# Four of sixteen expert half-products moved, and position rows by two rounded products, in a fused transformer block

### Which function is being tuned?

```python
emb = concat([cls, patches @ W + b], axis=1) + pos_emb          # 64 x 37 x 256
h = concat([emb, txt], axis=1)                                  # 64 x 69 x 256
h = h + attention(layernorm(h), W_Q, W_K, W_V) @ W_O.T
xt = layernorm(h)
gates = softmax of the two largest of xt @ w_gate.T, 0 elsewhere
h = h + sum(gates[:, e:e+1] * ((xt @ w_in[e].T) @ w_out[e].T) for e in range(8))
```

### Which lines change?

Four of the half-products leave their place. The first and the second stand around the last turn of the embedding, ahead of the first projections; groups 0, 13 and 14 have none; the loop over groups 1 to 12 takes numbers 2 to 13, the last group takes number 14, and number 15 follows the first two output projections, ahead of the first turned tile of the last stage. The position rows (57 rows: 2 x 19 positions and 19 times the bias) are rounded to a high part and a remainder, and each tile's rows are picked by a 57 x 128 slice of a 0/1 matrix, in two products that follow the six patch products of the tile. The loads of x come ahead of the position rows and of the 0/1 matrix, which ScalarE rounds at the start. The embedding loop of TensorE is written out.

```diff
-            sp.dma_start(posb_s[:], posb).then_inc(w_in_sem, 16)
-            sp.dma_start(sel_s[:], sel).then_inc(w_in_sem, 16)
             load_x(0)
+            sp.dma_start(pos_raw[:], posb.rearrange("k t d -> (k t) d")).then_inc(pos_in, 16)
+            sp.dma_start(sel_raw[:], sel).then_inc(pos_in, 16)
...
+            def position(dst, tile, start):
+                rows = sel_s[:, tile, :]
+                mm(dst, rows, pos_hi[:], start=start, stop=False)
+                return mm(dst, rows, pos_lo[:], start=False, stop=True)
...
-                    mm(dst, sel_s[:, 0, :], position(n * 2 + j), start=True, stop=False)
                     for c in range(KP):
-                        last = mm(dst, xs[:, 2 * slot + j, c, :], wp[:, c, :], start=False, stop=c == KP - 1)
+                        mm(dst, xs[:, 2 * slot + j, c, :], wp[:, c, :], start=c == 0, stop=False)
+                    if isinstance(n, int) and n == 0:
+                        pe.wait_ge(pos_ready, 2)
+                    last = position(dst, n * 2 + j, False)
...
-            with pe.Fori(1, ROUNDS) as r:
+            for r in range(1, ROUNDS):
...
-            turn(QUADS - 1, (B,))
...
+            expert((0, 0, 0))
+            turn(QUADS - 1, (B,))
+            pe.wait_ge(me_done, 1)
+            expert((1, 0, 1))
...
-            with engine.Fori(0, (GROUPS - 2) // 2) as r:
-                group(r * 2 + 1, 1, r)
-                group(r * 2 + 2, 0, r + 1)
+            with engine.Fori(0, MERGE_PAIRS) as r:
+                group(r * 2 + 1, 1, (r * 2 + 2, r + 1, 0))
+                group(r * 2 + 2, 0, (r * 2 + 3, r + 1, 1))
+            group(GROUPS - 3, 1, None)
+            group(GROUPS - 2, 0, None)
...
-            group(0, 0, 0)
+            group(0, 0, None)
             group_pairs(pe, group)
-            group(GROUPS - 1, 1, E - 1, last_group=True)
+            group(GROUPS - 1, 1, (2 * E - 2, E - 1, 0), last_group=True)
...
             out_projection(0, 0)
             out_projection(1, 1)
+            pe.wait_ge(me_done, 2 * E - 1)
+            expert((2 * E - 1, E - 1, 1))
             turn_mid(0, 0)
             gate(0, 0)
             gate_is_out(0)
+            pe.wait_ge(me_done, 2 * E)
             turn_gate(0)
...
+            act.wait_ge(pos_in, 32)
+            copy(pos_hi[:], pos_raw[:]).then_inc(pos_hi_ready, 1)
+            copy(sel_s[:], sel_raw[:]).then_inc(pos_ready, 1)
...
+            dve.wait_ge(pos_hi_ready, 1)
+            tt(out=pos_lo[:], in0=pos_raw[:], in1=pos_hi[:], op=ALU.subtract).then_inc(pos_ready, 1)
```

More of the change, by code:

```diff
@@ L30 @@
 XSLOT = 6
+NPOS = 3 * (PATCH_TILES + 1)
 SP1 = S + 1
@@ L39 @@
 EXPERT_STEP = 0
+MERGE_PAIRS = GROUPS // 2 - 2
 PAIRW = 3 * HD
@@ L87, in fusion_block @@
         psum = ctx.enter_context(nc.psum_tensor("psum", [P, 8, 512], F32))
-        w_in_sem = sem("patch_weights_in")
+        w_in_sem, pos_in = sem("patch_weights_in"), sem("positions_in")
+        pos_hi_ready, pos_ready = sem("pos_hi_ready"), sem("pos_ready")
         c_in = sem("constants_in")
@@ L132, in fusion_block @@
         wp = early.enter_context(nc.sbuf_tensor("wp", [P, KP, D], F32))
-        posb_s = early.enter_context(nc.sbuf_tensor("posb_s", [3, PATCH_TILES + 1, D], F32))
-        sel_s = early.enter_context(nc.sbuf_tensor("sel_s", [3, 2, P], F32))
+        pos_raw = early.enter_context(nc.sbuf_tensor("pos_raw", [NPOS, D], F32))
+        pos_hi = early.enter_context(nc.sbuf_tensor("pos_hi", [NPOS, D], F32R))
+        pos_lo = early.enter_context(nc.sbuf_tensor("pos_lo", [NPOS, D], F32R))
+        sel_raw = early.enter_context(nc.sbuf_tensor("sel_raw", [NPOS, PATCH_TILES + 1, P], F32))
+        sel_s = early.enter_context(nc.sbuf_tensor("sel_s", [NPOS, PATCH_TILES + 1, P], F32R))
         raw_qkv = early.enter_context(nc.sbuf_tensor("raw_qkv", [P, DC, 3 * D], F32))
@@ L226, in projection_bank, with last_bank_free @@
             return psum[:, step, :] if isinstance(g, int) and g == 0 else M
-        def last_bank_free(pe, g, kind, step, last_group=False):
+        def last_bank_free(pe, g, kind, step, merge, last_group=False):
             order = []
             for at in range(STEPS):
-                if at == EXPERT_STEP:
+                if at == EXPERT_STEP and merge is not None:
                     order.append(("expert", at))
@@ L244, in last_bank_free @@
             if kind == "expert":
-                pe.wait_ge(me_done, g + 1)
+                pe.wait_ge(me_done, merge[0] + 1)
             else:
@@ L385, in turn @@
                 last.then_inc(normed_used, 1)
-            pe.wait_ge(w_in_sem, 48)
-            mm(psum[:, CLASS_BANK, 0:D], sel_s[:, 1, :], position(PATCH_TILES), start=True, stop=True
-               ).then_inc(class_ready, 1)
+            pe.wait_ge(w_in_sem, 16)
             for n in range(PB):
@@ L393, in _ @@
                 if n == 0:
+                    position(psum[:, CLASS_BANK, 0:D], PATCH_TILES, True).then_inc(class_ready, 1)
                     pe.wait_ge(c_in, 80)
@@ L478, in turn_denominators, with expert @@
                 nc.tensor.transpose(psum[:, O_BANK, P:P + S], rden[:, c, :], ident[0:S, 0:S]).then_inc(pv_ready, 1)
-            def expert(e, mc):
+            def expert(merge):
+                _, e, mc = merge
                 pe.wait_ge(exp_in, e * 32 + 32)
@@ L486, in expert, with group @@
                 last.then_inc(me_ready, 1)
-            def group(g, par, e, last_group=False):
+            def group(g, par, merge, last_group=False):
                 for step in range(STEPS):
@@ L496, in group @@
                         scores(par if nxt else 1 - par, nxt, s + 1)
-                    if step == EXPERT_STEP:
-                        last_bank_free(pe, g, "expert", step, last_group)
-                        expert(e, par)
+                    if step == EXPERT_STEP and merge is not None:
+                        last_bank_free(pe, g, "expert", step, merge, last_group)
+                        expert(merge)
                     begun = not (isinstance(g, int) and g == 0 and step == 0)
@@ L506, in group @@
                     if not last_group:
-                        last_bank_free(pe, g, "proj", step)
+                        last_bank_free(pe, g, "proj", step, merge)
                         misc(g + 1, step)
@@ L515, in _ @@
             for step in range(STEPS):
+                if step == STEPS - 1:
+                    pe.wait_ge(me_done, 2)
                 misc(0, step)
@@ L527, in _ @@
             pe.wait_ge(on_ready, GROUPS * STEPS)
-            pe.wait_ge(me_done, GROUPS)
             def out_projection(i, j, rows=P):
@@ L636, in turned, with expert @@
                 last.then_inc(feat_ready, 1)
+            def expert(merge):
+                k, e, half = merge
+                act.wait_ge(me_ready, k + 1)
+                copy(me_slice(me_hi, e, half), M[:, 0:D]).then_inc(me_hi_done, 1)
             def turned_whole(n):
@@ L705, in turned_probs, with next_columns, group @@
                 copy(pt[:, c, :, 0:S].rearrange("p (b h) q -> p b h q", b=2), pt_banks()).then_inc(pt_done, 1)
[L707 to L711, removed]
+            def next_columns(g):
+                after(act, proj_ready, g * STEPS + (3 * DC))
+                copy(xg_hi[:], group_columns(g + 1)).then_inc(xs_hi, 1)
+            def group(g, par, merge, last_group=False):
                 for step in range(STEPS):
@@ L716, in group @@
                         exponentials((step + 1) % STEPS, s + 1)
[L717 to L724, removed]
+                    fresh = step == 0 and not (last_group or isinstance(g, int) and g == 0)
+                    if step == EXPERT_STEP and merge is not None:
+                        shifted_exponentials((step + 1) % STEPS, s + 1)
+                        if fresh:
+                            next_columns(g)
+                        expert(merge)
                         turned_probs(step, s)
@@ L805, in pair3 @@
                       ahead=None if last_pair else columns(feat_tb, 1))
-            act.wait_ge(me_done, GROUPS)
             act.wait_ge(on_ready, GROUPS * STEPS)
@@ L967, in normalised, with expert @@
                 last.then_inc(done, 1)
+            def expert(merge):
+                k, e, half = merge
+                dve.wait_ge(me_hi_done, k + 1)
+                tt(out=me_slice(me_lo, e, half), in0=M[:, 0:D], in1=me_slice(me_hi, e, half), op=ALU.subtract
+                   ).then_inc(me_done, 1)
             def norm1(n, others=(P, P)):
@@ L1055, in group @@
                         tt(out=xg_lo[:], in0=group_columns(g + 1), in1=xg_hi[:], op=ALU.subtract).then_inc(xs_lo, 1)
-                    if step == EXPERT_STEP:
-                        expert(g, e, par)
+                    if step == EXPERT_STEP and merge is not None:
+                        expert(merge)
                     if not (isinstance(g, int) and g == 0 and step == 0):
@@ L1206, in constants @@
         right[S + 3 + n] = part
```

(6 more changed lines are left out.)

### What did one profiled run look like?

The page is one execution under the profiler, slowest core; times in us unless marked ns, Lnnn a source line. Parts: engine busy times, 40 slices in busy tenths (PEclk is TensorE's granted clock), DMA queues, the critical chain, the costliest instruction groups (busy, mean ns, idle before and its releaser), DMA issues.

```text
span 822.5 us, 21967 instructions
## 1 busy us (share of the span) xinstructions
PE 759.3 (92%) x6803; PEld 575.6 (70%) x6803; DVE 608.4 (74%) x1811; ACT 464.3 (56%) x1398; POOL 398.7 (48%) x640
## 2 busy tenths in 40 slices
PE   5999699999999999999999999969999999999997
PEld 3777577767766776677667767647777777777774
DVE  0554377787778777877787778646888888888884
ACT  0443366676667666756675666534555555555553
POOL 0200244454445444544454445413777677676776
PEclk9999699999999999999999999757999999999999
DMA  9630002002011020020010200000000000000000
GB/s 293 249 115 0 2 2 104 2 2 102 0 41 61 0 102 0 0 102 0 23 79 0 102 0 0 1 1 4 18 19 19 19 15 18 20 20 17 15 20 24
DMA packets 13663, 33.09 MB, mean 40 GB/s; under 512 B 2159, under 2 KB 8818, under 8 KB 11581
## 3 DMA queue, kind: packets, MB, share of 16 engines
q1 hardware_dynamic: 13632, 32.70, 11.8%
HBM read 28.17 MB, written 4.52 MB: 40 GB/s over the span
## 4 chain that ended last, share of the span: by engine, by line
PE 28%; issue 24%; DVE 23%; POOL 12%; ACT 9%; DVEq 2%; DMA 1%; POOLq 0%; ACTq 0%; SPq 0%
PE psum L484 7%; PE psum L373 6%; POOL kbd_hi L845 5%; POOL kbd_lo L845 5%; DVE rowmax L1014 3%; PE psum L355 3%; DVE gtmp L1132 3%; ACT probs L690 2%; PE psum L357 2%; PE psum L356 2%; ACT pt L615 2%; DVE hid L1145 2%; PE psum L446 2%; ACT probs L699 2%; DVE stats L936 1%
## 5 line engine op out<-in xcount | busy, mean ns | idle before, releaser
L690 ACT ACTIVATE probs<-psum,rowmax 69x69 f32<-69x69 f32 x512 | 119.5, 312 | 110.1 <-DVE rowmax L1014 110.1
L864 POOL TENSOR_TENSOR rden<-recip,unit 69x128 f32<-69x128 f32 x128 | 51.2, 400 | 236.4 <-DVE recip L1032 236.4
L782 ACT ACTIVATE scaled<-psum,gtmp 128x256 f32<-128x256 f32 (+1 forms) x210 | 88.2, 471 | 57.3 <-DVE gtmp L1136 38.8
L355 PE MATMUL psum<-me_hi,x_h 128*128 128x512 f32 (+1 forms) x280 | 119.8, 428 | 0.1
L357 PE MATMUL psum<-me_lo,x_h 128*128 128x512 f32 (+1 forms) x280 | 111.3, 397 | 0.0
L356 PE MATMUL psum<-me_hi,x_l 128*128 128x512 f32 (+1 forms) x280 | 110.9, 396 | 0.0
L1014 DVE TENSOR_REDUCE rowmax<-psum 69x8 f32<-69x552 f32 x128 | 92.6, 723 | 8.9 <-PE psum L446 6.2
L458 PE MATMUL psum<-ident,probs 69*69 69x69 f32 x1024 | 94.6, 237 | 0.0
L1027 DVE TENSOR_REDUCE den<-probs 69x8 f32<-69x552 f32 x128 | 91.4, 714 | 0.0
L845 POOL TENSOR_TENSOR kbd_hi<-kt_hi,head_mask 128x280 fp32r<-128x280 f32 x128 | 83.5, 652 | 8.7 <-DVE kt_lo L1003 8.5
L615 ACT ACTIVATE pt<-psum 69x552 f32<-69x552 f32 x128 | 80.8, 631 | 11.3 <-PE psum L478 8.7
(11 more groups left out here) (106 smaller groups left out, 1709.9 us busy)
## 6 DMA issues: line engine op xcount, KB each, us to landing
win_s<-in_w_in SPq DMA_DIRECT2D x8, 1024.0 KB, 4.8
wout_s<-in_w_out SPq DMA_DIRECT2D x8, 1024.0 KB, 6.8
xs<-in_x_t SPq DMA_DIRECT2D x9, 768.0 KB, 8.0
out<-hid SPq DMA_DIRECT2D x69, 64.0 KB, 1.9
hid<-in_base SPq DMA_DIRECT2D x1, 1792.0 KB, 12.8
wp<-in_w_patch SPq DMA_DIRECT2D x1, 768.0 KB
raw_qkv<-in_w_qkv SPq DMA_DIRECT2D x1, 768.0 KB, 8.2
hid<-in_base SPq DMA_DIRECT2D x1, 256.0 KB, 8.7
```

The costliest lines, as they stand in the source:

```text
L355: mm(dst, l_hi, r_hi, start=start, stop=False)
L690: nc.scalar.activation(probs[:, c, (QUAD + h) * SP1:(QUAD + h) * SP1 + S], psum[0:S, 2 * c + 1, h * SP1:h * SP1 + S], ACT.Exp, bias=rowmax ...
L782: nc.scalar.activation(scaled[0:rows, e - DVE_E, :], psum[0:rows, e2, (e % 2) * D:(e % 2 + 1) * D], ACT.Copy, scale=gtmp[0:rows, 6 + j, e: ...
```

### What were the times without the change?

| what | before |
|---|---|
| time, median of 3 (lowest to highest) | 825.55 us (825.14 to 827.14) |
| profiled execution: its time, its span | 824.3 us, 822.5 us |
| busy: TensorE, VectorE, ScalarE, GpSimd | 759.3, 608.4, 464.3, 398.7 us |
| mean granted TensorE clock | 0.966 |
| chain that ended last: TensorE, issue, VectorE | 28%, 24%, 23% |
| expert half-products (L484): busy, on the chain | 59.5 us, 7% of the span |

### Did it help?

Run time went up by 0.77%.

| what | before | after |
|---|---|---|
| time, median (lowest to highest) | 825.55 us (825.14 to 827.14), 5 runs | 832.6 us (830.98 to 837.7), 5 runs |
| ratio, with its 95% interval | | 1.0077 (1.0052 to 1.0101) |
| profiled execution: its time, its span | 824.3 us, 822.5 us | 837.7 us, 835.5 us |
| mean granted TensorE clock | 0.966 | 0.948 |

The changed kernel is slower by 0.8%. Its profiled execution is the longest of the five, so the spans differ by more (13.0 us) than the medians (7.0 us).

A forecast was written before the change was run, and what follows sets the result against it. The prediction took TensorE, busy 92% of the span, to bound the kernel. Its terms, -6.5 (embedding) - 8 (attention) - 2.6 (before the projections) + 1.5 (last stage), came to about -15.5 us: 810 us, range 804 to 817.

The forecast's parts named there:

- A group without its half-product loses 2.7 us, 8 us in all: Attention: three groups without a half-product each lose 2.7 us of the 3.72 us it holds TensorE, 8 us in all.
- the strongest way to end slower: Attention: TensorE less dense in three groups, half clock stretches each by some 17 us; two give about 843 us; slower 0.06.
- Two rounded products give back 6.5 us: Embedding: two rounded products cost some 0.24 us instead of 0.6 us per tile; eighteen tiles give back 6.5 us.
- the wide 0/1 matrix costs no more than the earlier x gains: Embedding start: loading x first gains 0.7 us, counted away because the 0/1 matrix must be loaded and rounded first.
- Two half-products are free ahead of the projections, and the clock stays high: -2.6 us: Before the first projections: two half-products fill TensorE waits of about 4 us each; the clock stays high, another 2.6 us gained.
- The half-product in the last stage costs 1.5 us: Before the first turned tile: up to 7.4 us where the wait is 1 us, mostly paid back by earlier full clock: plus 1.5 us.

The follow-up runs named there:

- two buffers: The changed kernel, with the rounded columns in two buffers and made in step 3 of the group before, in every group: 900.29 us, ratio 1.0892.
- the moves alone: The changed kernel with the embedding, its position product and its loads put back, so only the four half-products move: 828.26 us, ratio 1.0056.
- the position part alone: The kernel before with only the embedding and loads of the change; all sixteen half-products stand as before: 829.18 us, ratio 1.0079.

### Why was the prediction wrong?

Forecast were 810 us and a gain of 15.5 us; measured were 832.6 us, a loss of 7 us, outside the range of 804 to 817. Of the four terms two came out as forecast within what the traces allow, and two had the wrong sign: attention (8 us less forecast; groups 0, 13 and 14 together took 9.4 us more in the profiled execution) and the embedding (6.5 us less forecast, 3.7 us more measured). These two make 27.6 of the 28.5 us between the forecast gain and the 13.0 us that the profiled execution lost; the medians differ by 7. The main cause is that two of the things moved or added were the cover or the condition of something else: the half-products covered the rounding of the next group's columns (groups 13 and 14 took 11.1 us more in the profiled execution, where 5.4 less were forecast), and the first tile could not end without the 0/1 matrix (the third tile started 7.0 us later).

- *A group without its half-product loses 2.7 us, 8 us in all.* This step failed. It took the 3.72 us of TensorE as time on the path. The rounding of the next columns (0.67 us on ScalarE, then 0.73 us on VectorE) ran under them in the kernel before; without them TensorE waits 2.95 us for it, step 0 is as long as it was (7.12 against 7.01 us), and at the wait the clock falls to 0.50, so that two steps of group 13 and five of group 14 take 4.71 us instead of 3.2. With the rounding moved ahead of the exponentials in these two groups the wait was 1.2 us and the kernel took 824.69 us, 1.0013 of the kernel before instead of 1.0077. With two buffers the wait at step 0 was gone, and group 13 ran its first steps 3.2 us apart at full clock without a half-product; but the rounding then held up other steps, TensorE waited up to 1.84 us behind each rounding, the clock fell also in groups that have a half-product, and the kernel took 900.29 us. Group 0, which has its columns ready, did gain 1.7 us, and 3.0 us with the moves alone, where the clock stayed full in it: so the forecast size fits where nothing was covered.
- *The clock falls in groups without a half-product: the strongest way to end slower, at 843 us, chance 0.06.* The clock did fall, but for another reason than the one given (fewer products in the group): it fell at a wait, and stayed full in a group without a half-product until a wait came. The size was smaller too: against the 24.8 us forecast for such a group, groups 13 and 14 took 5.4 and 11.1 us more, not 17 each. The chance was far too low. The trace of before had the pattern twice: 0.50 at the waits of 4.32 and 4.13 us ahead of the projections, and again behind one of 0.94 us in the last group.
- *Two rounded products give back 6.5 us, and the wide 0/1 matrix costs no more than the earlier x gains.* The product was mis-sized: 0.43 us of TensorE per tile instead of 0.24, so 3.3 us for the last sixteen tiles. The load was the larger error: x came 2.8 us sooner, but TensorE waits 7.74 us for the matrix in the first tile, and the clock falls there, which costs the second tile 2.2 us. With the position part alone the kernel took 829.18 us, 1.0079 of the kernel before. The matrix is late because its 57 rows move slowly: padded to 64 rows, 12% more bytes, it was there at 11.33 us instead of 17.40, and the third tile started 8.6 us sooner. With little else in flight the load of 57 rows kept 0.19 of the 16 DMA engines busy, at 79 GB/s, and that of 64 rows 0.97, at 201 GB/s. The Trainium skill (DMA: Bandwidth & Descriptors, "Why a DMA increments its semaphore by 16 and not by 1") says that a transfer uses the largest number of engines up to 16 that divides the size of its slowest dimension on both sides, here its rows, so 3 for 57 rows and 16 for 64. The two shares and the two landings agree with that.
- *Two half-products are free ahead of the projections, and the clock stays high: -2.6 us.* Right: the clock there is 1.00 instead of 0.50, and that stretch is 3.5 us shorter (3.2 us with the moves alone, from the eighth turn to the first row maximum).
- *The half-product in the last stage costs 1.5 us, because the clock comes back sooner.* Right, as far as the traces show. The first turned tile comes 4.4 us later behind the first output projection than before; but between the second and the third turned tile the clock is 1.00 instead of 0.69, and at the third tile 1.0 us is left. Against the two other kernels that have no half-product there (the position rows alone, and the half-product put back into attention) it is 2.4 and 2.6 us. The other 4.8 us that the last stage took in the profiled execution come behind the third tile (258.9 us, before 254.1), where those two kernels took 257.9 and 259.9 us: that loss is not shown to come from the half-product, and its cause stays open.

What stays open: by how much the clock alone, without the wait, costs in the median execution. How long it stays low behind a wait differs from group to group (two steps, five steps), and the time of the profiled execution is 5 us above the median. No run explains why the part of the last stage behind the third turned tile is the shortest in the kernel before, nor why groups 1 to 12 together took 2.5 us less after the change, and no run put right both the exposed rounding and the load of 57 rows.

### What carries over to other kernels?

Before a block of work is taken off the busiest engine, look at what the other engines do under it: if their chain for the next step needs that time, the block was cover, and the engine will wait instead of gaining. A wait of TensorE of one or two microseconds inside a dense loop costs more than its length when the clock falls at it, so read the granted clock after each wait in the trace of before, and price the new waits with it. A small load that a first result cannot end without belongs into the sum with its own landing time, and its row count matters as much as its bytes.

### What did the runs show of the hardware?

- In attention, the granted clock fell to 0.50 only at or behind a wait of TensorE of 0.92 us or more, in all eight traces, in groups with a half-product as in groups without. It fell at all seven waits of 2.9 to 3.0 us in groups 13 and 14, behind both waits of 1.2 us (the same groups with the rounding ahead) and behind all fourteen of 1.84 us (two buffers). Behind the one of 0.93 us in group 0 it fell in four of six traces and stayed at 1.00 in two; behind the one of 0.94 us in the last group it fell in all eight. The Trainium skill (TensorE: Matmul & The Clock Gate, "A second HAM failure mode: psum-queue depth-cycling") tells of a kernel in which TensorE idles briefly and often between groups of matmuls and the clock swings between its two levels. These traces agree that short pauses go ahead of a fall; here a single one of 1.2 us did.
- A load of 57 rows (541.5 KB) was waited for until 17.40 us, one of 64 rows (608 KB) in the same place until 11.33 us. The first kept 0.19 of the 16 DMA engines busy with little else in flight, the second 0.97.
- In groups 13 and 14 the clock came back after one to five steps of 4.7 us (3.2 at full clock) in which TensorE was busy throughout, in one case before the first was over; by these steps one such wait cost an estimated 1.5 to 7.5 us on top of its own length, and differently in the two groups of one execution.
